# Token mixing on one core: the low and high tables stored channel by channel instead of power by power

**Profile.** One profiled execution on the slowest core, in us unless ns is written; L12 is line 12 of the kernel. 1 busy time (PEld: TensorE's weight loads), 2 busy tenths in 40 slices (PEclk: granted clock), 3 DMA queues, 4 the chain that ended last, 5 costly groups with the idle time before them and its releaser, 6 DMA issues.

```text
span 1238.1 us, 22742 instructions
## 1 busy us (share of the span) xinstructions
PE 1024.9 (83%) x6818; PEld 622.6 (50%) x6912; DVE 1042.0 (84%) x2359; ACT 716.0 (58%) x1159; POOL 466.8 (38%) x618
## 2 busy tenths in 40 slices
PE   0006665666579999999999999999999999999997
PEld 0006565655435555555555555555555555555553
DVE  8999999999557888788888888888888788888885
ACT  6302333323456776677767666776776677667753
POOL 1675556455542323333223333322233333222321
PEclk9998989889889999999999999999999999999999
DMA  1001111111370000110100001001000110100001
GB/s 30 0 0 35 40 37 34 34 40 37 43 94 27 35 34 34 54 39 34 42 34 34 34 34 59 34 34 42 34 34 34 40 53 34 42 34 34 34 17 43
DMA packets 34417, 45.19 MB, mean 37 GB/s; under 512 B 12640, under 2 KB 22240, under 8 KB 34400
## 3 DMA queue, kind: packets, MB, share of 16 engines
q1 hardware_dynamic: 24912, 41.84, 9.5%
q0 software_dynamic: 9488, 3.15, 2.3%
HBM read 15.09 MB, written 16.78 MB: 26 GB/s over the span
## 4 chain that ended last, share of the span: by engine, by line
PE 50%; ACT 7%; issue 7%; DVE 6%; POOL 3%; POOLq 0%; ACTq 0%; DVEq 0%
PE bank L64 11%; PE bank L729 9%; PE bank L675 5%; PE bank L750 5%; PE bank L677 4%; PE bank L676 4%; PE bank L641 4%; PE bank L643 3%; PE bank L642 3%; ACT yt L816 3%; ACT x_hi L839 2%; DVE stats L910 2%; ACT p_hi L821 2%; POOL scale L598 2%; PE bank L713 1%
## 5 line engine op out<-in xcount | busy, mean ns | idle before, releaser
L463 PE MATMUL bank<-p,q 128*128 128x128 f32 x512 | 116.9, 314 | 175.6 <-DVE q L422 144.4
L729 PE MATMUL bank<-up,yt 128*128 128x512 bf16 x961 | 232.9, 379 | 3.4
L596 POOL TENSOR_SCALAR scale<-moments 128x1 f32<-128x1 f32 x128 | 28.3, 221 | 522.4 <-DVE moments L913 519.5
L463 PEld LDWEIGHTS bank<-p,q 128*128 128x128 f32 x512 | 87.9, 215 | 187.8 <-issue 109.3
L394 ACT ACTIVATE h_t<-bank 128x512 f32 (+1 forms) x64 | 66.7, 1042 | 162.4 <-PE bank L463 162.4
L729 PEld LDWEIGHTS bank<-up,yt 128*128 128x128 f16 x1024 | 98.8, 98 | 99.9 <-DVE hidden L970 0.6
L970 DVE SCALAR_TENSOR_TENSOR hidden<-bank,gates,silu 128x128 bf16<-128x128 f32 x512 | 140.7, 343 | 1.6 <-ACT silu L826 1.5
L821 ACT ACTIVATE p_hi<-bank 128x512 f16<-128x512 f32 x128 | 76.1, 594 | 83.5 <-PE bank L64 79.4
L750 PE MATMUL bank<-down,hidden_t 128*128 128x512 bf16 x481 | 116.0, 382 | 3.4 <-DVE hidden_t L978 1.7
L463 PE MATMUL bank<-p,q_part 128*128 128x128 f32 x512 | 110.0, 300 | 0.0
L826 ACT ACTIVATE silu<-bank 128x512 f32<-128x512 f32 x128 | 76.3, 596 | 55.8 <-PE bank L729 55.4
(11 more groups left out here) (152 smaller groups left out, 2313.9 us busy)
## 6 DMA issues: line engine op xcount, KB each, us to landing
out<-h_t SPq DMA_DIRECT2D x64, 256.0 KB, 2.0
h<-h_t SPq DMA_DIRECT2D x31, 512.0 KB, 2.9
c<-in_c SPq DMA_DIRECT2D x128, 64.0 KB, 2.2
up<-in_w POOLq DMA_DIRECT2D x16, 128.0 KB, 4.3
down<-in_w POOLq DMA_DIRECT2D x1, 1024.0 KB, 10.6
h_t<-in_log_dt SPq DMA_DIRECT2D x1, 128.0 KB, 2.9
h_t<-in_w_imag SPq DMA_DIRECT2D x2, 64.0 KB, 2.5
h_t<-in_log_w_real SPq DMA_DIRECT2D x2, 64.0 KB, 2.4
```

The source lines that it names most:

```text
L463: last = nc.tensor.matmul(PS[2 * p + s][:, h * P:(h + 1) * P], W[term][s][:, h, :, :].rearrange("p a1 a0 -> p (a1 a0)"), W["p"][p][:, :, s ...
L729: last = mm(F[2 * half + w][:], W["yt"][:, c, 0, k, :], W["up"][:, k, half, w, :], start=(k == 0), stop=(k == LC - 1))
```

**Starting point.**

- median of 3 runs: 1238.64 us (1238.49 to 1239.0)
- span of the profiled execution: 1238.1 us
- busy over the span: PE, DVE, ACT, POOL: 1024.9, 1042.0, 716.0, 466.8 us
- DVE, 200 to 300 us: 98.35 us busy
- L422 DVE `q` x64: 104.5 us, mean 1669 ns
- L414 DVE `p` x32: 60.2 us, mean 1882 ns
- L431 DVE `p` x32: 38.7 us, mean 1210 ns
- L426 DVE `q_part` x32: 33.3 us (29.1 and 4.2)
- L364 POOL `q_part` x32: 62.5 us (54.7 and 7.8)
- L357 POOL `p_part` x32: 66.7 us, mean 2083 ns

**Task.**

```python
def token_mixing(C, log_dt, log_w_real, w_imag, L):      # H=256 channels, N=64 modes, L=512 steps
    dt = exp(log_dt)
    Cc = C[..., 0] + 1j * C[..., 1]                       # C is x: (32, 256, 64, 2)
    w = -exp(log_w_real) + 1j * w_imag
    dtA = w * dt[:, None]
    Cm = Cc * (exp(dtA) - 1.0) / w
    return 2 * einsum('chn,hnl->chl', Cm, exp(dtA[:, :, None] * arange(L))).real

h = token_mixing(x, ...)                                  # (32, 256, 512)
h = h + attention(layernorm(h))                           # scores x.x^T over the 256 channels, softmax
h = h + mixture_of_experts(layernorm(h))                  # 8 experts, top 2
```

**Patch.** The four tables get the layout [partition, channel, power] in place of [partition, power, channel]. In `build_tables` the results are written through a view with the old order of indices (`by_power`), so each instruction goes through the elements in the old order and writes them 64 bytes apart (low tables) or 32 bytes apart (high tables). The last two instructions on the high tables also read them so. In `mix_tokens` the view `fine` needs no rearrangement: its innermost 16 or 8 powers lie side by side, where before two neighbouring powers lay 1,024 bytes apart. The number of instructions, their sizes, engines and waits stay as they are, and the coarse tables keep their layout.

```diff
--- before.py
+++ after.py
@@ -85,6 +85,9 @@
     CO0 = HI0 + FINE // FINE_LO
     ALL = len(POWERS)
     LO_HALF = FINE_LO // 2
+
+    def by_power(table):
+        return T[table][:].rearrange("p h a -> p a h")
 
     log_dt_here = sem("log_dt_here")
     inputs_here = sem("inputs_here")
@@ -150,7 +153,7 @@
             G.tensor_tensor(T["coarse_b"][:], T["frac"][:, co, :], T["size"][:, co, :], ALU.mult)
 
             def low_cosines(some):
-                G.tensor_tensor(T["lo_cos"][:, some, :], T["cosine"][:, some, :], T["size"][:, some, :], ALU.mult)
+                G.tensor_tensor(by_power("lo_cos")[:, some, :], T["cosine"][:, some, :], T["size"][:, some, :], ALU.mult)
 
             pool.wait_ge(waves_ready, 2)
             low_cosines(slice(0, LO_HALF))
@@ -254,17 +257,17 @@
 
 
             dve.wait_ge(waves_ready, 2)
-            step(V.tensor_tensor(T["lo_sin"][:], T["frac"][:, 0:HI0, :], T["size"][:, 0:HI0, :], ALU.mult))
+            step(V.tensor_tensor(by_power("lo_sin"), T["frac"][:, 0:HI0, :], T["size"][:, 0:HI0, :], ALU.mult))
 
 
             dve.wait_ge(hi_scaled, 1)
             co = T["cosine"][:, HI0:CO0, :]
             for to, v in (("hi_a", vr), ("hi_b", vi)):
-                step(V.tensor_tensor(T[to][:], co, v[:].unsqueeze(1).to_broadcast([P, CO0 - HI0, H]), ALU.mult))
+                step(V.tensor_tensor(by_power(to), co, v[:].unsqueeze(1).to_broadcast([P, CO0 - HI0, H]), ALU.mult))
             dve.wait_ge(sin_v_ready, 1)
-            V.tensor_tensor(T["hi_a"][:], T["hi_a"][:], T["sin_vi"], ALU.subtract)
+            V.tensor_tensor(by_power("hi_a"), by_power("hi_a"), T["sin_vi"], ALU.subtract)
             dve.wait_ge(sin_v_ready, 2)
-            V.scalar_tensor_tensor(out=T["hi_b"][:], in0=T["hi_b"][:], scalar=-1.0, in1=T["sin_vr"],
+            V.scalar_tensor_tensor(out=by_power("hi_b"), in0=by_power("hi_b"), scalar=-1.0, in1=T["sin_vr"],
                                    op0=ALU.mult, op1=ALU.subtract)
 
         @block.scalar
@@ -320,7 +323,7 @@
         return (g - p) * 2 * DMA + 4 * DMA
 
     def fine(table, q):
-        return T[table][:, :, bass.ds(q * HALF, HALF)].rearrange("p a h -> p h a")
+        return T[table][:, bass.ds(q * HALF, HALF), :]
 
     def low(table, q):
         return fine(table, q).unsqueeze(2).to_broadcast([P, HALF, A1, FINE_LO])
@@ -1077,8 +1080,8 @@
         with ExitStack() as token_stack:
             HI = FINE // FINE_LO
             T.update(tiles(token_stack, {
-                "lo_cos": ([P, FINE_LO, H], F32), "lo_sin": ([P, FINE_LO, H], F32),
-                "hi_a": ([P, HI, H], F32), "hi_b": ([P, HI, H], F32),
+                "lo_cos": ([P, H, FINE_LO], F32), "lo_sin": ([P, H, FINE_LO], F32),
+                "hi_a": ([P, H, HI], F32), "hi_b": ([P, H, HI], F32),
                 "coarse_a": ([P, M - 1, H], F32), "coarse_b": ([P, M - 1, H], F32), "quarter": ([P, 1], F32),
                 "signed_turn": ([P, 1], F32),
             }))
```

**Outcome.** The edit saved 2.8% of the run time.

The kernel takes 1203.86 us in the median (1202.53 to 1204.16, four runs), against 1238.59 us before. The ratio is 0.9717, 95% interval 0.9703 to 0.9731: faster by 2.8%. The profiled execution took 1202.53 us, with a span of 1200.7 us.

The account below looks back on a forecast made before the run. The prediction took VectorE to bound the mixing, with TensorE mattering more after the change. From 1238.6 us it took 38 us off for the mixing and added 9 us for strided table writes: about 1210 us, range 1198 to 1225 us.

Parts of the forecast that it names:

- What bounds the mixing: Mixing: VectorE bounds it, busy for 98.35 of 100 us, with a group at 7.32 us before the change.
- The product at 0.67 us: VectorE's low-times-high products in the mixing: 512 elements estimated at 0.67 us after the change, against 1.04 us before.
- The forecast 1.1 us a group on VectorE: Mixing groups: three VectorE products each save 0.37 us, together 1.1 us a group.
- the surplus of VectorE's products: Mixing: two products take 3.33 us together; time beyond 1.04 us each was read as VectorE waiting for GpSimd.
- Perhaps 0.3 us: Mixing: GpSimd's strided `q_part`, for which VectorE seems to wait, saves perhaps 0.3 us a group.
- the 5.9 us of the sum: Mixing: a group falls from 7.32 us to 5.9 us after the VectorE and GpSimd savings, before TensorE is considered.
- The step that failed: TensorE's clock: Mixing: TensorE matters more; 16 pairs 0.42 us apart need 6.8 us in slow stretches, 4.7 us a group on average.
- for the mix of both levels: Mixing: a group taken as 6.1 us, allowing for both TensorE levels, so 32 x 1.2 = 38 us come off.
- Forecast 9 us: Building the tables: strided writes add 9 us to the path, taken below 11 us in case only strided reads are dear.
- The 11 us that the prediction first worked out: Building the tables: `lo_sin` and four high-table passes written at 2.0 in place of 1.1 ns an element add 11 us.
- The strongest way to the other side: Mixing and tables: TensorE stays low, groups take 6.9 us, gain 13 us, strided writes cost 20 us: 1245 us; slower 0.03.

**Why the prediction was right, and where its sum was off.**

The main cause: VectorE sets the pace of the mixing, and its products with the low tables cost about one and a half times what they had to, because two neighbouring powers lay 1,024 bytes apart. With them side by side a product of 512 elements takes 0.68 us in place of 1.04 us. GpSimd, for which VectorE waits, gains by the same change. A group takes 5.69 us in place of 7.32 us, and the 32 groups take 186.54 us in place of 236.16 us.

- **What bounds the mixing.** The prediction said VectorE, and that held before and after: it is busy for 98.35 of 100 us and for 78.54 of 80 us, waits for GpSimd inside its instructions included.
- **The product at 0.67 us.** It was scaled from a table instruction whose operands lie side by side (2.28 us for 2048 elements). It measures 0.68 us. The forecast 1.1 us a group on VectorE is 3 x 0.36 us = 1.08 us. The Trainium skill (Vector Engine (DVE) Microarchitecture Reference, section 5.2, "Measured stream behaviour on trn2") says the same in general: a port has its full rate only while its elements come in runs of at least two adjacent 4-byte words. It gives 1.73 to 1.76 ns a column for sources that hop 4 KiB at every element, and about 75 ns an instruction. With the page's 75 ns taken off, the estimate for the product here is (1.04 - 0.075) / 512 = 1.88 ns with the hop, a little more than the page's figure.
- **Which table it was.** The prediction did not ask. With the low tables alone changed the group took 5.74 us and the kernel 1194.11 us; with the high tables alone 7.21 us and 1241.64 us. In these products the high factor is read 16 times at one place before it hops, the low factor hops at each element. The layout of the high tables is worth 0.05 to 0.10 us a group.
- **VectorE waits for GpSimd.** The prediction read the surplus of VectorE's products so, and it is shown: with GpSimd's two operations cut to 16 and 32 elements a partition, VectorE's operations fell to 0.68, 0.69, 0.68, 0.95 and 0.96 us and a group to 4.13 us in the mean, from 5.74. The Trainium skill (SBUF — State Buffer, "Who interferes with whom") states this too: a VectorE instruction with two SBUF inputs contends with a GpSimd instruction that reads SBUF, and the port pair that they share is an exclusive lock. The trace agrees that they wait: a pair of products takes 2.57 us where two take 1.36 us, the rest is the wait for GpSimd's `p_part`.
- **GpSimd's share, and a term that was missing.** "Perhaps 0.3 us" a group was forecast for its `q_part`. The wait that it causes fell from 1.20 us to 0.67 us, 0.53 us. With `lo_cos` alone changed, which GpSimd does not read, the group took 6.58 us, 0.74 us less than before; the 0.89 us still missing are 0.36 us of VectorE's own `q_part` and 0.53 us of this wait. The parts add up: 0.74 + 0.36 + 0.53 = 1.63 us. Of the 0.53 us, 0.33 us is GpSimd's own gain, as forecast: at the same place the wait went from 1.00 to 0.67 us (on the addition) and from 1.20 to 0.86 us (on the `p` product). The other 0.2 us was in no sum: before, the wait fell mostly on the `p` product, after, on the addition, and a group with the wait there is shorter in either kernel (7.14 against 7.32 us, 5.69 against 5.89 us). This is most of the distance from the 5.9 us of the sum to the measured 5.69 us.
- **The step that failed: TensorE's clock.** The sum gave a group 5.9 us, and then 6.1 us "for the mix of both levels", because TensorE was read to need 6.8 us for a group at its lower level (16 pairs of passes, 0.42 us apart). It measures 5.69 us. The granted clock in the mixing was 0.90 on average before, changing between TensorE's two levels, and is 1.00 from 200 to 280 us after: there was no mix. Before, the level made no difference to a group: 7.30 us in a stretch with 1.00 (240 to 260 us) and 7.33 us in one with 0.55 (220 to 227 us), both longer than 6.8 us. What passes at the lower level would cost a group of 5.7 us no run shows. With the group at 5.9 us the gain would have been put at 45 us in place of 38; it is 49.62 us.
- **The price of writing with strides.** Forecast 9 us, measured 8.55 us, and from the source named: writes are dear too, not reads alone. `lo_sin` takes 7.06 us in place of 4.42 us, 1.7 ns an element in place of 1.1. It and the last table instruction (3.83 in place of 2.28 us) give 4.2 us, the three other instructions on the high tables 1.4 to 1.5 us each. The 11 us that the prediction first worked out put the surplus at 0.9 ns an element; it measured 0.64 to 0.76 ns, and that the sum took 9 us was a choice without a row for it.
- **Not forecast.** Attention and experts, unchanged, took 3.67 us longer in the profiled execution, with GpSimd's first issue 2.2 us late. With only the low tables, only the high tables or only `lo_cos` changed they took 909.9, 911.8 and 911.9 us, and with all four tables changed but GpSimd's work in the groups cut down 911.9 us, with the first issue on time. So it is not a consequence of the layout as such. No run isolates what it is.

The gain was put 11.6 us too low, while attention and experts took an unforeseen 3.7 us more. The two went against each other, which was luck, and so the measured 1203.86 us lies only 6 us below the forecast 1210 us. The strongest way to the other side, with TensorE held at its lower level and a group at 6.9 us, didn't come about: the granted clock rose when the groups came closer together. Why it rose no run isolates. The parts above give the gain of a group without it, though at the lower level the 6.8 us would have been a bound above the measured group.

**What to carry to other kernels.**

For each operand of an element-by-element product ask how far apart two consecutive reads lie. An operand that is repeated along the innermost index may keep its strides, the one that varies there should lie side by side; here changing only the second kind took 1194.11 us against 1203.86 us for changing both. Of that difference 5.85 us are strided writes saved and 5.5 us the longer attention and experts of the latter, which no run explains; its own groups were 0.05 us slower each. And where two engines take turns, an operation that was not touched can become longer, when a wait moves to it: read the sum of a group, not the single rows.

**What the runs showed of the hardware.**

- VectorE's read hop of 1,024 bytes at each element costs 0.36 us in 512 elements, 0.70 ns each. The high table's hops, one in 16 elements, come on top with 0.03 us at most: the median of `q_part` was 1.04 us before and 1.01 us with the high tables alone changed, and 0.68 us with either layout of the high tables once the low ones lay side by side. No run tries another length of the hop in these products.
- Writes with hops of 64 bytes cost 0.64 ns an element more (`lo_sin`, 7.06 against 4.42 us). A read hop beside a write hop of the same 32 bytes adds little: the product that only writes `hi_a` with hops took 1.43 us more (7.90 against 6.47 us), the subtraction that also reads `hi_a` with hops 1.48 us more (7.95 against 6.47 us); GpSimd works beside both. The last instruction, which reads one source and writes with hops of 32 bytes, costs 0.76 ns an element more (3.83 against 2.28 us).
- Recorded durations of GpSimd's `q_part` are no measure of how long it holds VectorE up, since part of it runs beside VectorE's preceding instruction. From the end of that instruction to the point from which VectorE's next one has its undisturbed time left, the hold was 1.10 us before (237.97 to 239.07 us) and 0.78 us after (209.31 to 210.09 us).
- Where the hold falls matters: VectorE's addition otherwise starts 0.10 us after its own `p` product ends, and that gap costs nothing while GpSimd holds it up (waits of 1.00 against 1.20 us before, 0.67 against 0.86 us after). That the gap is the reason is worked out from these rows, not tested.
